# A two-block attention kernel: order of VectorE and GpSimd work in the second attention block

## What was changed

In the second block only, VectorE's chunk does the maxima of the fourth head and the reciprocal of the second head ahead of `normalise(n - 2)`; they came behind it before (the maxima) and behind both (the reciprocal). GpSimd's two residual sums of a group go from chunk 1 to chunk 3. At the end of the first block's MLP, three evictions of projections of the second block's first group are done ahead of the last norms there, and no longer at the start of the second block's program.

```diff
                 reciprocal(n, 0)
-                if n > 1:
+                if self_attn and n > 1:
                     normalise(n - 2)
                 if n > 0:
                     maxima(n, 3)
                 reciprocal(n, 1)
+                if not self_attn and n > 1:
+                    normalise(n - 2)
                 place(n, "B")
...
+            NEXT = FIRST + 3 if not self_attn else FIRST
+
+            def take_next():
+                for i in range(FIRST, NEXT):
+                    take_v(0, i, 0)
...
                 else:
-                    for i in range(FIRST, NP):
+                    for i in range(NEXT, NP):
                         take_v(0, i, 0)
...
-                if self_attn and c == 3 and g > 0:
-                    residuals(g)
-                if not self_attn and c == 1:
+                if c == 3 and (g > 0 or not self_attn):
                     residuals(g)
...
                 if g == G - 1:
                     behind.first_maxima()
+                    behind.take_next()
                 dve.wait_ge(front.rstd_done, g + LEAD + 1)
                 ahead_norm(g + LEAD)
                 norm_y(g)
```

More of the change, by code:

```diff
@@ L1018, in first_maxima @@
                     maxima(0, j)
-            link.take_first, link.first_maxima = take_first, first_maxima
+            NEXT = FIRST + 3 if not self_attn else FIRST
+            def take_next():
+                for i in range(FIRST, NEXT):
+                    take_v(0, i, 0)
+            link.take_first, link.first_maxima, link.take_next = take_first, first_maxima, take_next
             def program():
```

## The program it belongs to

```python
x = _ln(xx, ln1_g, ln1_b)
x = x + _mha(x, x, ..., causal=True)      # first block: 16 heads of 32, 128 keys
x = _ln(x, ln2_g, ln2_b)
x = x + _mha(x, ee, ..., causal=False)    # second block: 16 heads of 32, 77 keys

def _mha(x, y, ...):
    xn, yn = _ln(x, lnx_g, lnx_b), _ln(y, lny_g, lny_b)
    q, k, v = ...                          # projections of xn, yn, yn
    a = jax.nn.softmax(jnp.einsum('bhsd,bhtd->bhst', q, k) * D ** (-0.5), axis=-1)
    o = jnp.einsum('bhst,bhtd->bhsd', a, v)
    x_out = x + o @ li1_w + li1_b
    h = jax.nn.gelu(_ln(x_out, ln3_g, ln3_b) @ li2_w + li2_b, approximate=False)
    return x_out + h @ li3_w + li3_b
```

## The kernel as it stood

| What | Value |
|---|---|
| Median of three runs | 1859.11 us |
| The profiled execution's own time / its span | 1865.63 / 1863.4 us |
| Busy share of the span: PE, DVE, ACT, POOL | 87%, 74%, 63%, 60% |
| First maxima of four chunks of the second block in a row, start | 1105.51, 1113.20, 1121.71, 1129.21 us |
| The two residual sums of a group in that block (L1119, L1121), each | 1.27 us |
| DVE waiting for score matmuls (L890 on L524), 920 to 1290 us | 20.4 us, 30 times |

### Profiler output for the unedited kernel

One profiled execution on the slowest core, in us unless ns is written; L12 is line 12 of the kernel. 1 busy time (PEld: TensorE's weight loads), 2 busy tenths in 40 slices (PEclk: granted clock), 3 DMA queues, 4 the chain that ended last, 5 costly groups with the idle time before them and its releaser, 6 DMA issues. The chain is left out here.

```text
span 1863.4 us, 48218 instructions
## 1 busy us (share of the span) xinstructions
PE 1617.5 (87%) x16574; PEld 1233.4 (66%) x16574; DVE 1388.1 (74%) x4213; ACT 1172.3 (63%) x5394; POOL 1116.2 (60%) x1152
## 2 busy tenths in 40 slices
PE   6899999999988998899999999977989497899960
PEld 3566666666656775566666666665757497899960
DVE  5899999998885777788888888863774475475662
ACT  3888788887864443677777777753534265566640
POOL 3888888888653565656565656432227267760476
PEclk9999999999998998899999999978979699999985
DMA  3000000080000000000000000004001133342342
GB/s 108 13 8 13 8 13 7 8 225 2 2 2 1 1 1 4 4 5 4 6 4 5 4 6 2 2 2 125 27 24 60 40 96 100 107 131 75 100 126 75
DMA packets 116351, 72.03 MB, mean 39 GB/s; under 512 B 18832, under 2 KB 109968, under 8 KB 116112
## 3 DMA queue, kind: packets, MB, share of 16 engines
q1 hardware_dynamic: 98896, 47.85, 9.2%
q0 software_dynamic: 8192, 16.79, 3.2%
q10 hardware_dynamic: 9024, 4.33, 0.9%
HBM read 36.42 MB, written 32.51 MB: 37 GB/s over the span
## 5 line engine op out<-in xcount | busy, mean ns | idle before, releaser
L733 ACT ACTIVATE s_e<-bank,a_nmax 128x128 f32<-128x128 f32 (+1 forms) x2048 | 674.0, 372 | 161.8 <-DVE a_nmax L890 160.8
L1144 POOL TENSOR_TENSOR s_e<-s_e,a_rden 128x512 f32<-128x512 f32 (+1 forms) x512 | 443.2, 869 | 343.9 <-DVE a_rden L907 342.3
L733 ACT ACTIVATION_READ_ACCUMULATOR s_e<-bank,a_nmax 128x1 f32 x2048 | 475.9, 232 | 0.0
L543 PE MATMUL bank<-ident,s_e 128*128 128x128 f32 (+1 forms) x2048 | 326.0, 287 | 87.5 <-POOL s_e L1144 87.1
L543 PEld LDWEIGHTS bank<-ident,s_e 128*128 128x128 f32 (+1 forms) x2048 | 233.5, 147 | 234.8 <-POOL s_e L1144 197.1
L890 DVE TENSOR_REDUCE a_nmax<-bank 128x4 f32<-128x512 f32 (+1 forms) x512 | 283.4, 575 | 33.2 <-PE bank L524 33.0
L1842 ACT ACTIVATE f_he<-bank,f_w 128x128 f32<-128x128 f32 x608 | 173.4, 368 | 98.4 <-PE bank L1750 97.7
L899 DVE TENSOR_TENSOR s_eT<-bank,later 128x512 f32<-128x512 f32 x256 | 175.5, 685 | 47.0 <-PE bank L543 43.1
L2175 POOL DMA_INDIRECT f_h<-y_slots,f_slot_no x128 | 126.9, 992 | 113.3 <-DMA y_slots<-f_y 75.5
L903 DVE COPY s_eT<-bank 77x512 f32<-77x512 f32 x256 | 173.2, 676 | 15.6 <-PE bank L543 15.2
L1750 PE MATMUL bank<-f_xT,f_w 128*128 128x128 f32 x1216 | 166.3, 281 | 13.1 <-issue 10.9
(11 more groups left out here) (187 smaller groups left out, 2666.9 us busy)
## 6 DMA issues: line engine op xcount, KB each, us to landing
f_x<-x_slots SPq DMA_DIRECT2D x152, 64.0 KB
y_slots<-f_y SPq DMA_DIRECT2D x152, 64.0 KB
x_slots<-zeros SPq DMA_DIRECT2D x1, 4608.0 KB, 29.0
s_xin<-in_x SPq DMA_DIRECT2D x16, 256.0 KB, 2.9
f_xin<-in_x SPq DMA_DIRECT2D x16, 256.0 KB, 2.9
out<-xr ACTq DMA_DIRECT2D x16, 256.0 KB
x_slots<-zeros SPq DMA_DIRECT2D x1, 3072.0 KB, 13.3
x_slots<-zeros SPq DMA_DIRECT2D x1, 2048.0 KB, 26.9
```

The source lines that it names most:

```text
L543: last = nc.tensor.transpose(ps_t[j % 2][0:keys, bcols(b)], e[:, j, b, :], w.ident[:, :])
L733: last = nc.scalar.activation(e[:, j, b, :], ps_s[j][:, b * keys:b * keys + keys], ACT.Exp, bias=nmax[:, j, b:b + 1], accum_out=den[:, n % ...
L1144: nc.gpsimd.tensor_tensor(e[:, j, :, :], e[:, j, :, :], by, ALU.mult).then_inc(e_scaled, 1)
```

## Measured

Faster: a run takes 2.5% less time than it did.

The changed kernel took 1813.28 us (median of four runs, 1809.34 to 1815.87) against 1860.49 us for the kernel before. The ratio is 0.975, with a 95% interval of 0.9722 to 0.9777: 47 us faster, outside the predicted range of 1820 to 1848 us. The spans of the two profiled executions lie further apart than the medians, by 1863.4 - 1807.3 = 56.1 us: the profiled execution of the kernel before (1865.63 us) was slower than its median, and that of the kernel after (1809.34 us) faster. The medians are the result.

What follows compares the result with a forecast made beforehand. No engine was taken as full; each second-block chunk is a loop of dependent steps with waits. A group gains 2 x 0.55 + 0.33 + 0.4 = 1.8 us, 16 groups 29 us, other edits about 0: 1831 us, range 1820 to 1848 us.

Steps and rivals of the forecast that it cites:

- The step that the reciprocal starts 0.6 us earlier, and the next scores move up by about 0.55 us: Second block's chunks: second head's reciprocal ahead of the output's norm ends GpSimd's wait; about 0.55 us gained behind a K piece.
- The step that VectorE idles 0.33 us behind a V piece, and in chunk 1 nothing more, so that 0.33 us arrive: Chunk 1 of each group in the second block: VectorE's only idle time is 0.33 us, so the gain is 0.33 us.
- The step that in chunk 3, where further transposes wait for VectorE's copies, about 0.4 us arrive: Chunk 3 of each second-block group: further transposes ahead of the scores wait for VectorE's copies; gain about 0.4 us.
- The terms of the residual sums (about 0) and of the three evictions (0, or 1 us either way): Sums fit GpSimd's 3.20 us idle in chunk 3: about 0; evictions run once: 0, or 1 us either way.
- The strongest way to the other side: Later norm holds back the value products' bank, early reciprocal waits for exponentials; 0.2 us lost per chunk would make 1872 us.

## Review

### Why the prediction was wrong in size

The direction and the main mechanism held, and the gain was 47 us where 29 us were forecast.

**What the time was won by.** The main cause is the second head's reciprocal, which VectorE did behind the 0.75 us norm of the output while GpSimd and then TensorE waited for it. With the new order of VectorE's chunk alone (fourth maxima and second reciprocal ahead of the norm) the kernel took 1827.66 us against 1864.08 us, 36.4 us of the 47, and a group of four chunks went from 31.53 to 29.19 us. With only the reciprocal moved the group took 29.61 us, and with only the maxima moved 30.79 us. The other two edits together (the three early evictions on VectorE and GpSimd's residual sums in chunk 3), without the new order, gave 12.8 us (1850.95 against 1863.76 us). The two gains, 36.4 and 12.8 us, sum to 49.2 us, against 47.2 us for the whole change.

**The step that the reciprocal starts 0.6 us earlier, and the next scores move up by about 0.55 us.** This held, and was a little short. The idle 0.60 us of GpSimd and 0.63 us of TensorE both vanished. Of the two chunks with a K piece one became 0.57 us shorter, as forecast, and the other 0.64 us, the whole wait.

**The step that VectorE idles 0.33 us behind a V piece, and in chunk 1 nothing more, so that 0.33 us arrive.** Wrong: chunk 1 gained 0.51 us. VectorE had a second idle stretch there, of 0.15 us, ahead of the norm, which started 0.24 us behind the reciprocal in place of 0.09 us. The rows mark no releaser at it, so it was overlooked. The norm reads the value products, and these ended 0.07 us ahead of it; in the kernel after they end 0.36 us ahead. The work now put ahead of the norm fills the wait: with the maxima alone ahead of the norm, the distance between the two reciprocals fell from 1.29 to 1.11 us.

**The step that in chunk 3, where further transposes wait for VectorE's copies, about 0.4 us arrive.** Wrong: it gained 0.63 us. The rows before, and the rows after:

```profile
1118.95 0.68 DVE L903 COPY s_eT<-bank 77x512 f32<-77x512 f32 x1
...
1119.84 0.66 PE L475 MATMUL bank<-ident,z 128*128 128x128 f32 x4
...
1120.34 0.30 PE L480 MATMUL bank<-ident,s_yn 77*128 77x77 f32 x2
```

```profile
1052.09 0.68 DVE L903 COPY s_eT<-bank 77x512 f32<-77x512 f32 x1
...
1052.43 0.66 PE L475 MATMUL bank<-ident,z 128*128 128x128 f32 x4
...
1052.92 0.30 PE L480 MATMUL bank<-ident,s_yn 77*128 77x77 f32 x2
```

The four further transposes of z, the normed tokens (L475), wait, by the program, for VectorE's first copy, which had ended at 1118.90 us, 0.94 us ahead of them; after the change they start before the second copy (L903 above) has ended. Only the two of the context (L480) wait for that second copy. It ended at 1119.63 us, 0.71 us ahead of them, and ends at 1052.77 us, still 0.15 us ahead, in the kernel after. So the copies did not hold the transposes back, and the whole 0.6 us arrived. Together, the three sizes made the group's gain 2.34 us and not 1.8 us. The steady part is 36 us over the block in place of 29 us, by the traces: 30.4 us up to the last nine chunks, and an estimated 9 x 0.59 = 5.3 us in these.

**The terms of the residual sums (about 0) and of the three evictions (0, or 1 us either way).** This is the larger miss: together they gave 12.8 us. The sum was right for the steady groups, which stayed at 31.53 us with either edit. It was wrong in leaving out the first two chunks of the block, where 8.2 of the 12.8 us can be read off the traces. There TensorE waited 3.62 us for a V eviction that stood behind two norms of VectorE. It then waited 4.75 us for scalings that stood behind GpSimd's norm and 2 x 1.26 us of its residual sums, at a time when no earlier chunk's work was left to fill in. The early evictions let the first K piece start 3.0 us behind the four maxima in place of 6.2 us, and the later sums cut the second wait to 2.31 us.

**The clock.** The prediction took durations from the steady part, at full clock. Around these waits the kernel before ran at half of it: 12 us around the second wait have a granted clock of 0.50, the level of 1.2 GHz, and the eight transposes took 1.99 us there and 1.32 us in the kernel after, whose clock stayed at 1.00. By the Trainium skill, page "TensorE: Matmul & The Clock Gate", Part 1, "the default state is throttled, and activity releases the throttle"; the traces agree in part. In the kernel before the half clock stands around the idle stretches of 3.62 and 4.75 us. But it also stood ahead of the first of them (the q piece there took 2.07 us), and behind the same wait of 4.75 us the 12 us had a granted clock of 0.86 with the evictions moved alone, with the maxima moved alone and with the new order alone. So a wait there can cost more than its own length, and by how much differs from trace to trace.

With the evictions and the sums moved and the old order kept, it took 25.4 us from the first four maxima to the first output norm, 10.6 us less than before. The first K piece starts 3.2 us sooner behind these maxima (3.03 in place of 6.20 us), and from it to the transposes of chunk 1 it is 15.11 us in place of 20.15 us. Of these 5.0 us, 2.4 us are the shorter wait (2.31 in place of 4.75 us), from the residual sums. The matmuls ahead of it came 3.4 us sooner at the higher clock (among them a q piece of 1.13 in place of 2.07 us, a V piece of 1.09 in place of 1.74 us, eight transposes of 1.04 in place of 1.91 us), and 0.8 us of that went into a longer wait (1.13 in place of 0.35 us). The last 2.4 of the 10.6 us come behind the transposes of chunk 1. They are not shown to come from the edits, as a kernel with neither of them (the maxima moved alone) had most of them too (7.4 us there, against 9.7 us in the kernel before).

**The strongest way to the other side.** It did not come. The norm done later did not hold back the value products or anything else, as all four chunks became shorter. Of the early reciprocal's wait for exponentials, 0.20 us appeared when it stood directly behind the first one, and none in the steady groups of the full change, where the maxima stand between.

### What to carry to other kernels

In the list of an engine that serves several others, put the short operation that another engine waits for ahead of the long one whose result is used a chunk later, and put work without a wait in front of one that waits. Price the first and last rounds of a pipeline by themselves, from their own rows: an order that is free in the steady part can cost several microseconds there, and more if TensorE's clock is low around the wait. Before a gain is put down to the clock, compare traces of kernels that have the same wait. When adding up what a bottleneck engine has to spare, compare start to start with back-to-back operations, since short waits are not marked.

### What the runs showed of the hardware

The order in the engines' lists was the lever: with the same 48218 instructions the kernel became 47 us faster. The Trainium skill, page "TensorE: Matmul & The Clock Gate", section "Architectural detail: the array is 16× 32×32, not 1× 128×128", calls the queues of ScalarE and VectorE "strict FIFO"; the traces agree, since the 0.16 us reciprocal stood behind the norm until it was moved.

How fast the matmuls behind an idle stretch ran was not set by its length alone. One of 2.31 us ahead of the same transposes was followed by the full clock in one kernel and by a lower one in others: they took 1.32 us in the kernel after, but 1.73 us with the residual sums moved alone and 1.79 us with sums and evictions moved, where 6 us behind the wait show a granted clock of 0.72. Behind one of 4.75 us, 12 us had a granted clock of 0.50 in the kernel before, 0.74 with the reciprocal moved alone, and 0.86 in three others. What decides stays open.

The last nine chunks differ between kernels in more than the order explains. With the old order they took 75.75 us in the kernel before, 70.09 us with the evictions moved, 74.25 us with the sums moved and 70.28 us with both; with the new order 65.49 us in the full change and 69.18 us alone. The granted clock differs with them. In the kernel before, 30 us of that stretch, from 40.5 to 10.5 us ahead of the last output norm, look like this, by windows:

```profile
1223.00:1253.00 30.00, 25.59 (x267) 22.04 (x268) 19.11 (x56) 15.60 (x99) 12.19 (x16) 0.66 0.00 1
```

and in the kernel after:

```profile
1170.00:1200.00 30.00, 23.49 (x358) 18.12 (x356) 25.30 (x75) 20.70 (x130) 14.88 (x19) 1.00 0.01 2
```

In the same stretch it was 0.83 with the sums moved, 0.94 with the evictions and with both, and 0.88 with the new order alone. So among the kernels with one order, the lower the clock, the longer the nine chunks. The mean of the four is 72.6 us and of the two 67.3 us, a difference of 5.3 us, which is 9 x 0.59 us, the steady gain per chunk; as the clocks differ too, that match is no proof. With the maxima moved alone the nine chunks took 68.59 us, and with the reciprocal alone 67.18 us. The rest of the 10.3 us between the kernel before and the full change goes with the clock, and is one reason why the profiled spans lie 56 us apart and the medians 47 us. What makes the clock fall in one of these kernels there and not in another stays open; a single trace of each can't tell it.
